# First tokens loaded tile by tile, constants moved to another queue, last stores split: a macaron FFN-attention-FFN kernel

## The diff under test

x's first four tiles are loaded by four transfers with a semaphore each. The identity and the scales ag and au go into ScalarE's DMA queue at the start; ad, mask and parity go there behind x's second group. Only what needs a constant waits for it. TensorE makes 28 transposes of the identity into a free PSUM bank as soon as the identity is in. The first four tiles are normalised by scalar_tensor_tensor into four buffers (two of them are the activation buffers). The last group's four output tiles are stored by one transfer each, as each tile is added up.

```diff
@@ -99,11 +99,11 @@
     s = Fields()
     s.stage_in = [sem(f"{tag}_stage_in{i}") for i in range(2)]
     (s.w_hi, s.w_split, s.bn, s.stats, s.var_eps, s.rstd, s.xn, s.t_done, s.x_hi, s.x_lo, s.gate_done, s.up_done,
-     s.silu, s.h, s.h_hi, s.h_lo, s.down_done, s.acc_done, s.acc_scaled, s.acc_free, s.scale_in, s.ad_halved) = (
+     s.silu, s.h, s.h_hi, s.h_lo, s.down_done, s.acc_done, s.acc_scaled, s.acc_free, s.scale_in, s.ad_in, s.ad_halved) = (
         sem(f"{tag}_{n}") for n in (
             "w_hi", "w_split", "bn", "stats", "var_eps", "rstd", "xn", "t_done", "x_hi", "x_lo", "gate_done",
             "up_done", "silu", "h", "h_hi", "h_lo", "down_done", "acc_done", "acc_scaled", "acc_free", "scale_in",
-            "ad_halved"))
+            "ad_in", "ad_halved"))
     return s
 
 
@@ -130,13 +130,12 @@
     return M
 
 
-def ffn_scales(sp, s, M, A):
+def ffn_scales(act, s, M, A):
 
     full = NM - 1
     for dst, n in ((M.ag, "ag"), (M.au, "au")):
-        sp.dma_start(dst[:, 0:full], A[n]).then_inc(s.scale_in, 16)
-        sp.dma_start(dst[0:width(full), full:NM], A[f"{n}_tail"]).then_inc(s.scale_in, 16)
-    sp.dma_start(M.ad[:, :], A["ad"].partition_broadcast(P)).then_inc(s.scale_in, 16)
+        act.dma_start(dst[:, 0:full], A[n]).then_inc(s.scale_in, 16)
+        act.dma_start(dst[0:width(full), full:NM], A[f"{n}_tail"]).then_inc(s.scale_in, 16)
 
 
 def ffn_load(sp, s, M, A, first, layers):
@@ -204,6 +203,41 @@
             rstd(n * NG + g)
 
 
+def ffn_opening_xn(M, t):
+
+    return (M.xn if t < 2 else M.act)[:, t % 2, :]
+
+
+def ffn_opening_tensor(pe, s, M, C, ps):
+
+    for t in range(7):
+        for k in range(KD):
+            pe.transpose(ps[:, 4, k * P:(k + 1) * P], C.ident[:, :], C.ident[:, :])
+    for half in range(2):
+        pe.wait_ge(s.xn, 2 * half + 2)
+        for t in (2 * half, 2 * half + 1):
+            for k in range(KD):
+                last = pe.transpose(ps[:, t, k * P:(k + 1) * P], ffn_opening_xn(M, t)[:, k * P:(k + 1) * P], C.ident[:, :])
+        last.then_inc(s.t_done, 1)
+
+
+def ffn_opening_vector(dve, s, M, X, x_tile_in, ps):
+
+    for t in range(GT):
+        dve.wait_ge(x_tile_in[t], 16)
+        last = dve.bn_stats(M.bn[:, t, :], X(0, t))
+    last.then_inc(s.bn, 1)
+    dve.wait_ge(s.bn, 1)
+    ffn_aggregate(dve, s, M)
+    dve.wait_ge(s.rstd, 1)
+    for t in range(GT):
+        dve.scalar_tensor_tensor(out=ffn_opening_xn(M, t), in0=X(0, t), scalar=M.mv[:, t, 0:1],
+                                 in1=M.rstd[:, t:t + 1].to_broadcast([P, D]), op0=ALU.subtract, op1=ALU.mult)\
+            .then_inc(s.xn, 1)
+    ffn_token_rests(dve, s, M, ps, 0, 0, 0)
+    ffn_token_rests(dve, s, M, ps, 0, 1, 2)
+
+
 def ffn_transposes(pe, s, M, C, ps, g, half, bank):
 
     pe.wait_ge(s.xn, GT * g + 2 * half + 2)
@@ -267,8 +301,7 @@
         down(g, n, NM - 1)
 
     if not opened:
-        ffn_transposes(pe, s, M, C, ps, first * NG, 0, 0)
-        ffn_transposes(pe, s, M, C, ps, first * NG, 1, 2)
+        ffn_opening_tensor(pe, s, M, C, ps)
     for n in range(first, first + len(layers)):
         more = n + 1 < first + len(layers)
         if opened and n == first:
@@ -307,9 +340,9 @@
             tokens()
 
     if not opened:
-        act.wait_ge(s.scale_in, 80)
         ffn_token_parts(act, s, M, ps, first * NG, 0, 0)
         ffn_token_parts(act, s, M, ps, first * NG, 1, 2)
+        act.wait_ge(s.scale_in, 64)
     for n, w in enumerate(layers, first):
         with act.Fori(0, NG - 1) as i:
             group(n * NG + i, w, True)
@@ -364,7 +397,7 @@
     dve.tensor_tensor(M.hT[1][0:r, m % HR, :], a, f32(M.hT[0][0:r, m % HR, :]), ALU.subtract).then_inc(s.h_lo, 1)
 
 
-def ffn_vector(dve, s, M, X, x_in, ps, first, layers, opened, tokens):
+def ffn_vector(dve, s, M, X, x_tile_in, x_in, ps, first, layers, opened, tokens):
 
     def residual(g, xg, w):
         for t in range(GT):
@@ -383,7 +416,7 @@
             ffn_hidden(dve, s, M, ps, g, w, m)
             if m == 4 and next_xg is not None:
                 if not isinstance(next_xg, int):
-                    for arrived in x_in[1:]:
+                    for arrived in x_in:
                         dve.wait_ge(arrived, 16)
                 ffn_statistics(dve, s, M, X, next_xg)
             if m == 5 and next_xg is not None:
@@ -401,17 +434,12 @@
             tokens(NM)
 
     if not opened:
-        dve.wait_ge(s.scale_in, 80)
+        ffn_opening_vector(dve, s, M, X, x_tile_in, ps)
+        dve.wait_ge(s.scale_in, 64)
+        dve.wait_ge(s.ad_in, 16)
         dve.tensor_scalar(M.ad[:, :], M.ad[:, :], 0.5, None, ALU.mult).then_inc(s.ad_halved, 1)
         dve.wait_ge(s.ad_halved, 1)
         dve.sem_inc(s.acc_free, GT)
-        ffn_statistics(dve, s, M, X, 0)
-        dve.wait_ge(s.bn, 1)
-        ffn_aggregate(dve, s, M)
-        ffn_normalise(dve, s, M, X, 0, 0, 0)
-        ffn_normalise(dve, s, M, X, 0, 0, 1)
-        ffn_token_rests(dve, s, M, ps, 0, 0, 0)
-        ffn_token_rests(dve, s, M, ps, 0, 1, 2)
     for n, w in enumerate(layers, first):
         if opened and n == first:
             group(n * NG, 0, w, 1, m0=1)
@@ -1666,8 +1694,9 @@
         merged = {n: nc.dram_tensor(f"merged_{n}", a.shape, FP32, kind="Internal").ap() for n, a in raw.items()}
         L0 = Layer(A["L0_gate"], A["L0_up"], A["L0_down"], scaled=True)
         L1 = Layer(merged["gate"], merged["up"], merged["down"], scaled=False)
-        const_in, consts, x_out = (sem(n) for n in ("const_in", "consts", "x_out"))
-        x_in = [sem(f"x_in{g}") for g in range(NG)]
+        ident_in, const_in, consts, x_out = (sem(n) for n in ("ident_in", "const_in", "consts", "x_out"))
+        x_tile_in = [sem(f"x_tile_in{t}") for t in range(GT)]
+        x_in = [sem(f"x_in{g}") for g in range(1, NG)]
         kinds = {"f0": [L0], "f01": [L0, L1], "f1": [L1]}
         run = []
         s_ffn = ffn_sems(sem, "ffn")
@@ -1716,16 +1745,14 @@
         def x_load(engine, g):
 
             engine.dma_start(x[:, g * GT:(g + 1) * GT, :],
-                             A["x"][g * GROUP:(g + 1) * GROUP, :].rearrange("(t p) d -> p t d", p=P)).then_inc(x_in[g], 16)
+                             A["x"][g * GROUP:(g + 1) * GROUP, :].rearrange("(t p) d -> p t d", p=P))\
+                .then_inc(x_in[g - 1], 16)
 
         @block.sync
         def _(sp):
-            x_load(sp, 0)
-            for dst, n in ((C.ident, "ident"), (C.mask, "mask"), (C.parity, "parity")):
-                sp.dma_start(dst[:, :], A[n]).then_inc(const_in, 16)
+            for t in range(GT):
+                sp.dma_start(x[:, t, :], A["x"][t * P:(t + 1) * P, :]).then_inc(x_tile_in[t], 16)
             for n, (p, s, chain_) in enumerate(run):
-                if chain_ and n == 0:
-                    ffn_scales(sp, s, M_ffn, A)
                 if chain_ and L1 in chain_.layers:
                     merge_stored(sp)
                 if chain_ and n:
@@ -1738,22 +1765,23 @@
                     attn0_load(sp, s, attn[p][0], A)
                 else:
                     attn1_load(sp, s, attn[p][0], A, s_ffn, passes_before(n))
-            for g in range(NG):
-                if chain_:
-                    done = NG * (chain_.first + len(chain_.layers) - 1) + g + 1
-                    sp.wait_ge(s.acc_free, GT + GT * done)
-                else:
-                    over(sp, len(run))
+            for g in range(NG - 1):
+                done = NG * (chain_.first + len(chain_.layers) - 1) + g + 1
+                sp.wait_ge(s.acc_free, GT + GT * done)
                 sp.dma_start(out[g * GROUP:(g + 1) * GROUP, :].rearrange("(t p) d -> p t d", p=P),
                              x[:, g * GT:(g + 1) * GT, :]).then_inc(x_out, 16)
-            sp.wait_ge(x_out, 16 * NG)
+            for t in range(NT - GT, NT):
+                sp.wait_ge(s.acc_free, GT + NT * (chain_.first + len(chain_.layers) - 1) + t + 1)
+                sp.dma_start(out[t * P:(t + 1) * P, :], x[:, t, :]).then_inc(x_out, 16)
+            sp.wait_ge(x_out, 16 * (NG - 1 + GT))
 
         @block.gpsimd
         def _(pool):
             pool.memset(C.minus_half[:, :], -0.5).then_inc(consts, 1)
             pool.wait_ge(consts, 1)
-            pool.wait_ge(const_in, 48)
             for n, (p, s, chain_) in enumerate(run):
+                if n:
+                    pool.wait_ge(const_in, 32)
                 if chain_:
                     released = {"a0": attn0_released, "a1": attn1_released}[run[n - 1][0]] if n else None
                     ffn_pool(pool, s, M_ffn, C, chain_.first, chain_.layers, opened(n), released)
@@ -1768,7 +1796,7 @@
 
         @block.tensor
         def _(pe):
-            pe.wait_ge(const_in, 48)
+            pe.wait_ge(ident_in, 16)
             for n, (p, s, chain_) in enumerate(run):
                 if n == merge_after:
                     merge_tensor(pe, s_merge, M_merge, ps)
@@ -1786,8 +1814,14 @@
 
         @block.scalar
         def _(act):
```

(14 more changed lines are left out.)

## The program it belongs to

```python
def _layernorm(x, axis=-1, eps=1e-05):
    m = jnp.mean(x, axis=axis, keepdims=True)
    v = jnp.var(x, axis=axis, keepdims=True)
    return (x - m) / jnp.sqrt(v + eps)

def _L0_ffn_ref(x, Wg, Wu, Wd, ag, au, ad):
    gate = jnp.einsum('bsh,ih->bsi', x, Wg) * ag
    up = jnp.einsum('bsh,ih->bsi', x, Wu) * au
    h = jax.nn.silu(gate) * up
    out = jnp.einsum('bsi,hi->bsh', h, Wd) * ad
    return out

x = x + 0.5 * _L0_ffn_ref(_layernorm(x, axis=-1), L0_ffn_Wg, ...)
x = x + _L0_attn_ref(_layernorm(x, axis=-1), ...)
x = x + 0.5 * _L0_ffn_ref(_layernorm(x, axis=-1), L0_ffn_Wg, ...)
x = x + 0.5 * _L1_ffn_ref(_layernorm(x, axis=-1), ...)
x = x + _L1_attn_ref(_layernorm(x, axis=-1), ...)
x = x + 0.5 * _L1_ffn_ref(_layernorm(x, axis=-1), ...)
```

## Where the time went without the edit

| | before |
|---|---|
| time, median of 3 runs | 2366.92 us (2365.67 to 2370.93) |
| profiled execution, its own time | 2365.7 us |
| its span in the trace | 2363.8 us |
| TensorE (PE) busy | 2265.4 us, 96% |
| VectorE (DVE) busy | 1015.0 us, 43% |
| ScalarE (ACT) busy | 717.0 us, 30% |
| GpSimd (POOL) busy | 762.5 us, 32% |
| PE on the chain that ended last | 85% of the span |

### Profiler output for the unedited kernel

One profiled execution on the slowest core, in us unless ns is written; L12 is line 12 of the kernel. 1 busy time (PEld: TensorE's weight loads), 2 busy tenths in 40 slices (PEclk: granted clock), 3 DMA queues, 4 the chain that ended last, 5 costly groups with the idle time before them and its releaser, 6 DMA issues.

```text
span 2363.8 us, 36031 instructions
## 1 busy us (share of the span) xinstructions
PE 2265.4 (96%) x13942; PEld 1877.9 (79%) x13942; DVE 1015.0 (43%) x2530; ACT 717.0 (30%) x1548; POOL 762.5 (32%) x668
## 2 busy tenths in 40 slices
PE   6999997989999899999999999999999998999999
PEld 5888886778888778888888888877778776888887
DVE  2333234336566633233242222458777775232221
ACT  1212110035445422121111111136666664121111
POOL 5500001524444572000640000536666667700000
PEclk9999998599999999999999999999999999999999
DMA  5200002800000031000220000100000001300000
GB/s 159 64 0 0 0 1 86 300 1 2 0 0 1 4 109 33 1 0 0 81 68 1 0 0 0 54 19 2 2 3 2 2 2 50 86 18 18 0 18 18
DMA packets 39712, 71.17 MB, mean 30 GB/s; under 512 B 5248, under 2 KB 7040, under 8 KB 39584
## 3 DMA queue, kind: packets, MB, share of 16 engines
q1 hardware_dynamic: 28560, 49.36, 7.2%
q10 hardware_dynamic: 11024, 20.06, 2.4%
HBM read 56.76 MB, written 12.65 MB: 29 GB/s over the span
## 4 chain that ended last, share of the span: by engine, by line
PE 85%; DVE 6%; issue 4%; POOL 2%; ACT 2%; DMA 1%; SPq 0%; DVEq 0%; POOLq 0%; ACTq 0%
PE ps L227 41%; PE ps L244 20%; PE ps L634 6%; PE ps L1218 3%; PE ps L1256 3%; PE ps L1241 2%; PE ps L1227 2%; PE ps L1632 2%; PE ps L1272 2%; PE ps L212 1%; DVE sb_a_p L1476 1%; PE ps L1289 1%; POOL sb_a_p L607 1%; PE ps L1629 1%; DVE sb_a_sums L937 1%
## 5 line engine op out<-in xcount | busy, mean ns | idle before, releaser
L227 PE MATMUL ps<-sb_ffn_xT_hi,sb_ffn_gate_hi 128*128 128x512 f32 (+1 forms) x704 | 275.6, 391 | 2.4 <-DVE sb_ffn_xT_lo L348 2.4
L244 PE MATMUL ps<-sb_ffn_down_hi,sb_ffn_hT_hi 128*128 128x512 f32 (+1 forms) x704 | 276.3, 392 | 0.0
L227 PE MATMUL ps<-sb_ffn_xT_lo,sb_ffn_gate_hi 128*128 128x512 f32 (+1 forms) x704 | 274.9, 391 | 0.0
L227 PE MATMUL ps<-sb_ffn_xT_hi,sb_ffn_gate_lo 128*128 128x512 f32 (+1 forms) x704 | 274.9, 390 | 0.0
L227 PE MATMUL ps<-sb_ffn_xT_hi,sb_ffn_up_lo 128*128 128x512 f32 (+1 forms) x704 | 274.2, 389 | 0.0
L227 PE MATMUL ps<-sb_ffn_xT_lo,sb_ffn_up_hi 128*128 128x512 f32 (+1 forms) x704 | 274.1, 389 | 0.0
L244 PE MATMUL ps<-sb_ffn_down_hi,sb_ffn_hT_lo 128*128 128x512 f32 (+1 forms) x704 | 274.1, 389 | 0.0
L244 PE MATMUL ps<-sb_ffn_down_lo,sb_ffn_hT_hi 128*128 128x512 f32 (+1 forms) x704 | 274.1, 389 | 0.0
L227 PE MATMUL ps<-sb_ffn_xT_hi,sb_ffn_up_hi 128*128 128x512 f32 (+1 forms) x704 | 274.0, 389 | 0.0
L302 ACT ACTIVATE sb_ffn_hT_hi<-sb_ffn_act 128x512 fp32r<-128x512 f32 (+1 forms) x176 | 111.2, 632 | 523.9 <-DVE sb_ffn_act L361 523.9
L361 DVE SCALAR_TENSOR_TENSOR sb_ffn_act<-ps,sb_ffn_act 128x512 f32<-128x512 f32 (+1 forms) x88 | 60.8, 691 | 430.3 <-PE ps L227 430.3
(11 more groups left out here) (173 smaller groups left out, 4575.2 us busy)
## 6 DMA issues: line engine op xcount, KB each, us to landing
sb_ffn_stage<-in_L_gate SPq DMA_DIRECT2D x20, 256.0 KB, 2.7
sb_ffn_stage<-in_L_up SPq DMA_DIRECT2D x20, 256.0 KB, 2.7
sb_ffn_stage<-in_L_down SPq DMA_DIRECT2D x20, 256.0 KB, 2.6
sb_ffn_stage<-merged_gate SPq DMA_DIRECT2D x20, 256.0 KB, 2.7
sb_ffn_stage<-merged_up SPq DMA_DIRECT2D x20, 256.0 KB, 2.7
sb_ffn_stage<-merged_down SPq DMA_DIRECT2D x20, 256.0 KB, 2.6
sb_a_stage<-in_a_w SPq DMA_DIRECT2D x18, 256.0 KB, 5.4
out<-sb_x SPq DMA_DIRECT2D x4, 1024.0 KB, 4.3
```

What stands on the lines that cost most here:

```text
L227: last = pe.matmul(ps[0:width(m), 2 * (m % 2) + i, :], w[a][:, c:c + width(m)], M.xT[b][:, k, :], start=(k == 0 and q == 0), stop=(k == KD ...
L244: last = pe.matmul(ps[:, 4 + t, :], M.hT[a][0:width(m), m % HR, t * P:(t + 1) * P], M.down[b][0:width(m), m, :], start=(m == 0 and q == 0) ...
```

## Timing with the edit

New time over old: 0.9973, so close to no change.

The changed kernel took 2360.97 us (median of 7, 2360.05 to 2362.64), beside 2370.43 for the kernel before (7 executions, 2364.64 to 2370.93): a ratio of 0.9973, 95% interval 0.9962 to 0.9984. In a second comparison the same two kernels came out at 2363.04 (11) and 2368.28 (21), ratio 0.9981 (0.9972 to 0.9990). Either kernel spreads over 7 to 9 us from one execution to the next, so single medians say little. Over all executions on record the mean was 2367.9 us for the kernel before (62) and 2362.1 for the changed one (18): 5.8 us less, 0.25%, where 8.1 was forecast. Set by set the means differ by 7.2 us in the first comparison and by 4.9 in the second.

The account below looks back on a forecast made before the run. The prediction took TensorE to bound the kernel nearly throughout, except in the first 24 us and after the last matmul. Head 6.5 plus tail 1.6 made 8.1 us less, so 2358.8 us, range 2355.5 to 2362.2.

Parts of the forecast that it names:

- 6.5 at the head: Opening up to the FFN: 6.6 us from earlier statistics plus 0.5, less some contention with the x burst, about 6.5 us.
- the first term of the head: Opening: statistics of the first tokens end at about 6.2 us instead of 12.78, worth 6.6 us.
- x complete at 5 to 6 us, statistics done at 6.2, 6.6 us earlier: Opening: x's four transfers issued first, half a microsecond apart, 2.7 us to land 256 KB, so statistics end 6.6 us earlier.
- Four buffers bring the first matmul to 15: First tokens' chain: four buffers instead of two refilled bring the first FFN matmul from 24.49 to about 15 us.
- TensorE will wait for the weights, so the head is worth what GpSimd moves: First FFN: TensorE starts 9 us earlier but waits at the second to fourth gate/up pair; GpSimd moves by 6.6 us only.
- the term for contention: Opening: some contention with the x burst, taken off 6.6 + 0.5 to leave about 6.5 us.
- the 0.5 us of slack that the forecast added: Fourth gate/up pair: GpSimd finished it at 44.91, 0.49 us before TensorE took it at 45.40; counted as 0.5 us gain.
- the forecast's own way to the other side: Opening: x burst with ad and mask starves weight stages, GpSimd gains only 2 us, time 2364; no separate chance given.
- Tail 1.6 us, because three quarters of the last store go out early: After the last matmul: final 1 MB store takes 4.3 us, a 256 KB transfer 2.7, so 1.6 us go.

## Looking back

### Why the prediction was right in kind and too large in size

The forecast was 8.1 us less, 2358.8 us (range 2355.5 to 2362.2): 6.5 at the head, 1.6 at the tail. The first median, 2360.97 us, lies inside the range, but that was in part luck: eleven later executions had a median of 2363.04, outside it. The change itself was smaller than forecast: means over 62 executions of the kernel before and 18 of the changed one differ by 5.8 us. The traces show 2.7 to 4.2 us at the head and 2.2 at the tail, 4.9 to 6.4 in all. The step that failed is the first term of the head, 6.6 us for statistics that end earlier: it measured 4.1 and 4.4.

**The main cause.** The kernel is faster because rstd (the reciprocal standard deviation) of the first tokens, on which all of GpSimd's weight splits and all token work wait, comes 4.2 us earlier in the first traces and 4.4 in the second (3.6 to 4.9 by any pair), and because the end of the kernel waits 2.2 us less for its last store. Everything between rstd and the fourth hidden tile, from where TensorE runs through the first FFN without a pause in either kernel, gained nothing and gave 0.2 to 1.5 us back. This is read from traces: no run has the head's changes without the tail's. The first three columns are times from the start of the span, by the chain of waits; the last two are differences:

| | rstd done | first FFN matmul | fourth hidden tile | rstd to first matmul | rstd to fourth tile |
|---|---|---|---|---|---|
| before, first trace | 14.69 | 24.49 | 45.40 | 9.8 | 30.7 |
| before, second trace | 14.17 | 23.97 | 45.53 | 9.8 | 31.4 |
| changed, first trace | 10.53 | 20.43 | 42.71 | 9.9 | 32.2 |
| changed, second trace | 9.76 | 19.66 | 41.35 | 9.9 | 31.6 |
| changed, tensor_scalar kept | 10.45 | 19.28 | 42.24 | 8.8 | 31.8 |
| changed, 2 MB of x later | 9.38 | 19.27 | 41.43 | 9.9 | 32.1 |
| changed, scales behind x | 8.91 | 18.81 | 40.65 | 9.9 | 31.7 |

**x complete at 5 to 6 us, statistics done at 6.2, 6.6 us earlier: this step failed first, by 1.7 to 2.5 us.** x's last tile landed at 7.93 and 7.15 us in two traces, and the statistics ended at 8.66 and 7.88 (12.78 and 12.26 before): 4.1 and 4.4 us earlier. The forecast put 2.7 us, the median landing of a 256 KB weight piece, on a transfer that shares its stretch with the rest of x, the identity, the scales and two weight pieces; x's fourth tile took 5.84 and 5.06. In the kernel before, x as one transfer ahead of everything landed at 0.72 + 5.8 = 6.5 us; split, and beside the scales in a second queue, it landed later in these two traces. In the first traces the gain of 4.1 us is made up so: ad, which nothing waits for any more, had landed at 9.58, 1.65 us after x's last tile lands now; halving ad no longer stands ahead of the statistics (0.7); and three of the four tiles have their statistics taken before the last one lands, so that 0.70 us follow it instead of 2.48 (1.8). With the scales moved behind x it landed at 6.31 in the one trace taken, and 322 GB/s moved between 4 and 5.5 us, where four traces with the scales at the start had 151 to 213. So sharing with the scales is what that step left out; how much of the delay is theirs is not shown.

**Four buffers bring the first matmul to 15: wrong.** It came at 20.43 and 19.66. From rstd to the first matmul it was 9.8 us before and 9.9 after. VectorE's timeline of the kernel before and of the changed one has the normalisations:

```profile
14.72 2.24 DVE L340 TENSOR_SCALAR sb_ffn_xn<-sb_x,sb_ffn_mv,sb_ffn_rstd 128x512 f32<-128x512 f32 x2 [1.53 <-POOL sb_ffn_rstd L164]
19.09 1.00 DVE L340 TENSOR_SCALAR sb_ffn_xn<-sb_x,sb_ffn_mv,sb_ffn_rstd 128x512 f32<-128x512 f32 x2 [2.13 <-PE ps L212]
```

```profile
10.57 2.77 DVE L234 SCALAR_TENSOR_TENSOR sb_ffn_xn<-sb_x,sb_ffn_mv,sb_ffn_rstd 128x512 f32<-128x512 f32 x2 [1.51 <-POOL sb_ffn_rstd L163]
```

The wait for the first transposes (2.13 us) is gone, but the four normalisations took 5.5 us in a row, where the old ones with the wait took 2.24 + 2.13 + 1.00 = 5.4. Two things took the gain. The old second pair ran while GpSimd was idle (18.79 to 22.57) at 0.50 us a tile, the old first pair beside GpSimd's weight splits at 1.12; without the wait nearly all of the four run beside the splits (10.51 to 15.49). With tensor_scalar kept in the four buffers they took 4.4 us, and the first matmul came 1.1 us sooner after rstd; scalar_tensor_tensor added the other 1.1. GpSimd was slower beside the new form too: its first low part took 1.57 us, with tensor_scalar beside it 1.31, and later ones take 1.29. The Trainium skill, in "SBUF — State Buffer", section "Who interferes with whom", says that a VectorE instruction with two SBUF inputs contends with a GpSimd instruction that reads SBUF. The new form has two, x and the broadcast rstd. GpSimd's slow-down agrees; for VectorE's it is not shown, as no run has the new form away from GpSimd's splits and tensor_scalar was slower beside them too.

**The 28 early transposes** had no term in the sum and brought none: they ran from 3.81 to 9.93, TensorE then idled 3.47, 0.72 and 2.37 us with eight transposes between one pause and the next, and the first FFN matmuls started 0.43 us apart until 23.2, as they had before until 27.6. The granted clock was 1.00 from 10 to 13 us, while TensorE idled, and 0.51 from 13 to 16. The later windows of the changed kernel give the granted clock ahead of the DMA share and GB/s, in the last columns:

```profile
16.00:20.00 4.00, 1.97 (x8) 1.57 (x8) 2.11 (x3) 2.32 (x3) 0.00 (x0) 0.50 1.06 395
20.00:24.00 4.00, 3.57 (x10) 2.87 (x11) 0.71 (x2) 0.42 (x1) 3.25 (x4) 0.58 0.85 298
24.00:28.00 4.00, 4.00 (x18) 3.04 (x17) 0.38 (x1) 0.69 (x1) 3.00 (x4) 1.00 0.31 113
```

0.50 is the lower of the two levels, 1.2 GHz, while TensorE did 16 transposes with gaps; it reached 2.4 GHz only after 2.8 us of FFN matmuls. In the kernel before the column reads 1.00 from 24.4 to 28 us though the first matmuls start 0.43 us apart, so there the lower rate is read from their spacing alone.

**TensorE will wait for the weights, so the head is worth what GpSimd moves: right in kind, missed in the term for contention.** GpSimd's split of the third hidden tile's gate and up weights ended TensorE's new wait of 1.09 us. But the 0.5 us of slack that the forecast added was outweighed: GpSimd was 4.2 us ahead at rstd and only 2.0 at the first down piece (20.58 instead of 22.57), as x's next 3 MB, which fill the DMA engines there, set out only 1.8 us earlier than before (9.14 instead of 10.90) and now carry ad and mask with them; what ad and mask add is not shown. That this burst starves the weights was the forecast's own way to the other side, and it came true in part. With 2 MB of x loaded later, GpSimd idled 1.25 us there instead of 5.10 and TensorE never waited for weights. Yet the fourth tile still came 32.1 us after rstd, as 13 matmuls instead of seven ran at the lower rate. So the wait for the weights is real, but removing it alone did not shorten the head in that execution.

**Tail 1.6 us, because three quarters of the last store go out early: mechanism right, size 2.2.** The gap from the last addition to the end of the span fell from 4.7 us to 2.5. The 256 KB stores take 2.1 us from issue to landing (median of the four), less than the load's 2.7 that was used. The four last stores put alone into the kernel before left 2.9 us in its one trace; its time could not be told from no change.

**The distance of 9.5 us between the first two medians** is no evidence of a larger gain. Executions of one and the same kernel differ by up to 9 us, and two traces of the kernel before part where the granted clock was 1.00 in one and 0.79 in the other between 500 and 516 us, far from the change. The second comparison of medians gave 5.2 us.

### What to carry to other kernels

Price a transfer in the opening by the traffic that shares its stretch, not by its landing time in a quiet one, and try to keep transfers of short rows, though small in bytes, away from the first transfer that everything waits for (here one trace speaks for it). When several engines start from one value, move that value first: buffers and warm-up work behind it bring nothing if another chain from the same value ends later. A gain of a quarter of a per cent is read from stretches of the trace and from many executions, not from two medians.

### What the runs showed of the hardware

A load issued in SyncE's queue while ScalarE's queue held megabytes did not begin to share at once. The first down piece was issued at 12.82; the DMA view by queue (packets, MB, share of 16 engines' time) has none of its packets from 12.9 to 16.9 us, and then a third of all packets from 17.0 to 20.5:

```profile
q10 hardware_dynamic: 747, 1.03, 101.7%
```

```profile
q10 hardware_dynamic: 480, 0.95, 71.0%
q1 hardware_dynamic: 240, 0.45, 34.3%
```

(q10 is ScalarE's queue, q1 SyncE's.) In the kernel before, the piece issued at 16.70 sent no packet until about 20 us either; with 2 MB of x loaded later, the piece issued at 11.65 had packets from about 13.8 us on. The Trainium skill, in "DMA: Bandwidth & Descriptors", section "Queues, rings and completion order", says that each DMA engine takes turns between the queues it has work for; the second stretch agrees, the first does not look so, and the trace does not tell where the piece waited in those four microseconds.
